# Token numbers through a TensorE transpose, dense products of ones in TensorE's pauses, and redone orders in a one-core decoder layer

**Trace summary.** How to read it: one execution, slowest core, us unless ns; L and a number is a source line. 1 busy time by engine, 2 the same in 40 slices (tenths; PEclk the granted TensorE clock), 3 DMA queues, 4 the chain that set the end, 5 groups by cost and what they waited for, 6 DMA issues and landing times.

```text
span 167.8 us, 3785 instructions
## 1 busy us (share of the span) xinstructions
PE 148.3 (88%) x1307; PEld 105.9 (63%) x1307; DVE 114.6 (68%) x289; ACT 92.3 (55%) x157; POOL 50.4 (30%) x98
## 2 busy tenths in 40 slices
PE   7469999899997789999989949999999999999930
PEld 7459495445734379968958746776455865546720
DVE  3629576699978999215543889689469992688730
ACT  0391827999879998037874422345363471456500
POOL 6645887230782000000586030020000300440062
PEclk9955599999969995559999996999999999999996
DMA  4999999700053000000025100000000000020011
GB/s 135 292 214 342 396 266 84 79 0 4 0 70 59 0 6 0 4 0 0 4 33 77 19 0 4 0 2 4 0 2 4 0 0 0 31 94 4 0 63 63
DMA packets 10073, 9.88 MB, mean 59 GB/s; under 512 B 2309, under 2 KB 9349, under 8 KB 10056
## 3 DMA queue, kind: packets, MB, share of 16 engines
q1 hardware_dynamic: 7060, 7.28, 17.9%
q0 software_dynamic: 1536, 2.10, 6.4%
q10 hardware_dynamic: 1460, 0.27, 1.2%
HBM read 8.60 MB, written 1.05 MB: 57 GB/s over the span
## 4 chain that ended last, share of the span: by engine, by line
PE 65%; DVE 10%; POOL 6%; DMA 5%; issue 4%; ACT 4%; ACTq 3%; DVEq 0%; POOLq 0%
PE bank L1885 16%; PE bank L1902 8%; PE bank L1741 6%; DMA ids_sb<-in_ids_dram 5%; PE bank L1854 5%; PE bank L1868 4%; PE bank L1653 3%; PE bank L1598 2%; POOL out_dram L639 2%; PE bank L1687 2%; POOL k_hi L525 2%; PE bank L1688 2%; PE bank L1668 2%; PE bank L1753 2%; DVE stats L1060 2%
## 5 line engine op out<-in xcount | busy, mean ns | idle before, releaser
L533 POOL TENSOR_TENSOR rstd<-var,minus_half 128x4 f32<-128x4 f32 x6 | 6.9, 1146 | 68.1 <-DVE var L1071 68.0
L826 ACT ACTIVATE work<-work 128x512 f16<-128x512 f32 (+1 forms) x24 | 14.4, 609 | 19.1 <-DVE work L1240 18.8
L1240 DVE SCALAR_TENSOR_TENSOR work<-bank,sc,w_st 128x512 f32<-128x512 f32 (+1 forms) x24 | 17.2, 726 | 9.3 <-PE bank L1885 3.0
L818 ACT ACTIVATE w_st<-bank,sc 128x512 f32<-128x512 f32 (+1 forms) x24 | 15.8, 665 | 13.2 <-PE bank L1854 7.0
L1246 DVE TENSOR_TENSOR work<-work 128x512 f16<-128x512 f32 (+1 forms) x24 | 15.5, 664 | 3.7 <-ACT work L826 3.5
L1885 PE MATMUL bank<-ctx_nat,upT 128*128 128x512 f16 x64 | 15.6, 379 | 0.0
L1885 PE MATMUL bank<-ctx_nat,gateT 128*128 128x512 f16 x64 | 15.4, 379 | 0.0
L639 POOL DMA_INDIRECT out_dram<-x_sb,rows_i x8 | 7.9, 984 | 24.5 <-DVE x_sb L1275 23.0
L1902 PE MATMUL bank<-downT,work 128*128 128x256 f16 x128 | 15.2, 273 | 0.0
L1902 PEld LDWEIGHTS bank<-downT,work 128*128 128x128 f16 x128 | 12.3, 98 | 3.0 <-DVE work L1246 0.7
L631 POOL DMA_INDIRECT x_sb<-in_x_dram,rows_i x8 | 13.1, 1633 | 2.9 <-issue 1.8
(11 more groups left out here) (286 smaller groups left out, 319.4 us busy)
## 6 DMA issues: line engine op xcount, KB each, us to landing
work<-in_x_dram SPq DMA_DIRECT2D x2, 512.0 KB, 6.0
ctx_nat<-in_ctx_dram SPq DMA_DIRECT2D x1, 1024.0 KB, 10.2
up_nat<-in_w_up_dram SPq DMA_DIRECT2D x1, 1024.0 KB, 9.3
gate_nat<-in_w_gate_dram SPq DMA_DIRECT2D x1, 1024.0 KB, 11.4
down_nat<-in_w_down_dram SPq DMA_DIRECT2D x1, 1024.0 KB, 10.8
x_sb<-in_proj_b_dram SPq DMA_DIRECT2D x1, 1024.0 KB, 18.4
convw_sb<-in_conv_w_dram SPq DMA_DIRECT2D x1, 576.0 KB, 5.8
w_st<-in_wq_dram ACTq DMA_DIRECT2D x1, 128.0 KB
```

Of the source, the lines that this page charges most:

```text
L818: nc.scalar.activation(silu_sb[:, k % 2, 0:n], src[:, 0:n], ACT.Silu, scale=col["silu_x" if moe else "silu_f"]).then_inc(silu_ready, 1)
L826: nc.scalar.activation(hid_hi[:, k % HID, 0:n], hid[:, k % HID, 0:n], ACT.Copy).then_inc(hidhi_ready, 1)
L1240: stt(hid[:, k % HID, 0:n], src[:, 0:n], col["hid_x" if moe else "hid_f"], silu_sb[:, k % 2, 0:n], ALU.mult, ALU.mult).then_inc(hid_ready, 1)
```

**Old kernel.**

| what | value |
|---|---|
| time, median of 3 | 173.83 us (174.19, 173.83, 168.09) |
| profiled execution, own time | 169.64 us |
| its span in the trace | 167.8 us |
| mean granted TensorE clock | 0.889 of full |
| busy: PE, PEld, DVE | 148.3, 105.9, 114.6 us |
| busy: ACT, POOL | 92.3, 50.4 us |
| chain that ended last, largest shares | PE 65%, DVE 10%, POOL 6%, DMA 5% |

**Task.**

```python
x = x + attn(layernorm(x))       # conv over 3 tokens -> q, k, v of 64; 8 heads; blocks of 16; proj
x = x + experts(layernorm(x))    # expert = min(clip(id, 0, 12499) // 3125, 3); silu(x Wg) * (x Wu) @ Wd
x = x + ffn(layernorm(x))        # ternary w_up, w_gate, w_down of 1024 x 256; silu(up) * gate @ down
```

**Change tried.** Token numbers are loaded by two transfers on SP's queue as rows (8 x 128), turned into numbers on GpSimd, transposed by TensorE and copied by VectorE; before, four transfers on ScalarE's queue wrote single numbers to partitions. The warm-up of twelve fp32 products becomes seven fp16 products of ones with 512 columns, seven more stand ahead of the transpose of token numbers, and three ahead of the first mixed values. The sigmoid table is loaded before the first gate and not at the start. The lists of all engines and the bank plan are redone.

```diff
+        id_rows = sb("id_rows", [8, P], I32)
+        id_rows_f = sb("id_rows_f", [8, P])
-        ids_sb = sb("ids_sb", [P, 8], I32)
+        ids_sb = sb("ids_sb", [P, 8])
...
@@ sync: behind the first half of x and conv_w
+                    for b in range(2):
+                        sp.dma_start(id_rows[4 * b:4 * b + 4, :].rearrange("m (t r) -> m t r", t=2),
+                                     ids.rearrange("m (t b r) -> b m t r", t=2, b=2)[b]).then_inc(dma["ids"], 16)
@@ gpsimd
+            def id_values():
+                pool.wait_ge(dma["ids"], 32)
+                tell(id_rows_ready, nc.gpsimd.tensor_copy(id_rows_f[:, :], id_rows[:, :]))
             def members():
-                pool.wait_ge(dma["ids"], 64)
+                pool.wait_ge(ids_ready, 1)
...
+            slots()
             lanes()
+            earlier()
             identity()
+            halves()
             minus()
-            halves()
-            earlier()
             folds()
+            root(1, 0)
+            id_values()
             counting()
-            root(1, 0)
-            slots()
+            members()
             key_rows()
-            members()
@@ scalar: issues, then the list
-            src = ids.rearrange("m (t b r) -> t b r m", t=2, b=2)
-                for t in range(2):
-                    for b in range(2):
-                        act.dma_start(ids_sb[W * t:W * t + W, :].rearrange("p (m b) -> p b m", b=2)[:, b],
-                                      src[t, b]).then_inc(dma["ids"], 16)
...
-            silu_table()
             conv_norm()
...
-            value_weights()
+            score_norm()
             ctx_norm()
             proj_norm()
-            score_norm()
-            out_weights()
+            keys(0)
             score_weights(0)
-            bias_norm()
-            abs_sum(0)
-            keys(0)
             values(0)
...
             t_high(0, 7)
+            abs_sum(0)
+            abs_sum(1)
+            keys(1)
             abs_sum(2)
...
             sorted_heads(1)
+            silu_table()
             gate_in(0)
@@ vector
+            def id_columns():
+                src = filled(dve, "ids")[:, 0:8].rearrange("p (b m) -> p m b", b=2)
+                nc.vector.tensor_copy(ids_sb[:, :].rearrange("p (m b) -> p m b", b=2), src).then_inc(ids_ready, 1)
...
             normalise(1, 0, range(0, 4))
+            conv_scale()
+            id_columns()
+            conv_high()
             features_low(0, 0)
...
@@ tensor
+            def id_columns():
+                o = begin("ids")
+                pe.wait_ge(id_rows_ready, 1)
+                end("ids", nc.tensor.transpose(o[:, 0:8], id_rows_f[:, :], ident[0:8, 0:8]))
-            def warm_up(n):
+            def dense(o, n):
                 for i in range(n):
-                    mm(bank[7][:, 0:P], ones[:, :], ones[:, :], start=True, stop=True)
+                    mm(o[:, :], ones16[:, :], ones16[:, 0:1].to_broadcast([P, NT]), start=True, stop=True)
+            def keep_warm(name, n):
+                dense(begin(name), n)
+                early.add(name)
...
-                pe.wait_ge(dve_set, 1)
-                warm_up(12)
+                pe.wait_ge(dve_set, 7)
+                dense(bank[7], 7)
                 pe.wait_ge(ident_ready, 1)
             start()
+            keep_warm("ids", 7)
+            id_columns()
+            conv_norm()
             transposes(1, 0)
-            conv_norm()
             weight_transposes("wq", wq_sb, 0)
-            weight_transposes("wv", wv_sb, 2)
             weight_transposes("wk", wk_sb, 1)
             conv_kv(0, range(0, 6))
-            count_places()
...
+            keep_warm(("u", 0, 0), 3)
             mixed_values(0)
             scores(1)
             heads_out(0)
...
```

More of the change, by code:

```diff
@@ L43 @@
 LN_AT = {name: k for k, name in enumerate(LN_ORDER)}
-SCALARS = ("w_pow", "w_inv", "w_scale", "k_scale", "a_pow", "a_inv", "a_scale", "f_ww", "f_scale", "tb_scale",
-           "pow_c", "inv_c", "c_scale", "y_part", "y_bound", "y_pow")
+SCALARS = ("w_pow", "w_inv", "w_scale", "k_scale", "a_pow", "a_inv", "a_scale", "tb_scale", "pow_c", "inv_c",
+           "c_scale", "f_ww", "f_scale", "y_part", "y_bound", "y_pow")
 POOL_SCALARS = ("silu_x", "hid_x", "c2", "y_x", "y_inv", "y_mul", "p_inv", "p_scale", "x_mul", "silu_f",
@@ L240, in decoder_kernel @@
         dve_set = sem("dve_set")
+        id_rows_ready = sem("id_rows_ready")
+        ids_ready = sem("ids_ready")
         below_ready = sem("below_ready")
@@ L326, in decoder_kernel @@
         read_by = {"wqT": [(wT_ready, 2)], "wkT": [(wT_ready, 4)], "norm": [(pw_ready, 1)],
-                   "places": [(places_ready, 2)], "asum": [(pa_ready, 1)], "wvT": [(wT_ready, 6)],
+                   "places": [(places_ready, 2)], "ids": [(ids_ready, 1)], "asum": [(pa_ready, 1)], "wvT": [(wT_ready, 6)],
                    "A0": [(A_hi_ready, 1), (A_ready, 1)],
@@ L362, in decoder_kernel @@
                 read_by["gate", k] = [(hid_ready, k + 1)]
-        uses = ((("tr1", 0, 0), 0), (("tr1", 0, 1), 1), ("norm", 2), ("wqT", 3), ("wvT", 4), ("wkT", 5),
[4 rows of a table removed]
-            (("ctx", 2), 0), ("gsum", 6), (("ctx", 0), 1), (("kv", 1), 7), ("wsum", 6), (("s", 0), 3),
[7 rows of a table removed]
[L376 to L387, removed]
@@ new lines, in decoder_kernel @@
+        uses = (("ids", 0), ("norm", 1), (("tr1", 0, 0), 2), (("tr1", 0, 1), 3), ("wqT", 4), ("wkT", 5),
+            (("kv", 0), 6), ("A0", 7), ("A1", 1), ("asum", 0), (("ctx", 0), 4), ("crow", 2), (("ctx", 2), 5),
+            (("ctx", 3), 3), ("call", 0), ("wvT", 2), (("ctx", 1), 6), (("v", 0), 7), (("q", 0), 0), ("yb", 2),
[10 rows of a table added]
+            (("mup", 0), 3), (("mup", 1), 0), (("proj", 1, 0), 6), (("proj", 1, 1), 2), (("mup", 2), 5),
+            (("mup", 3), 7), (("mdn", 0), 1), (("mdn", 1), 4), (("tr2", 1, 0), 3), (("tr2", 1, 1), 0),
+            (("mdn", 2), 6), (("mup", 4), 2), (("mdn", 3), 5), (("mup", 5), 1), (("mup", 6), 4), (("mup", 7), 3),
+            (("mdn", 4), 7), (("mdn", 5), 0), (("tr3", 0, 0), 6), (("tr3", 0, 1), 2), (("mdn", 7), 5),
+            (("mdn", 6), 1), (("up", 13), 4), (("gate", 9), 7), (("gate", 8), 3), (("up", 9), 0), (("up", 10), 6),
+            (("up", 8), 2), (("gate", 14), 1), (("up", 11), 5), (("gate", 11), 2), (("gate", 10), 0),
+            (("gate", 12), 3), (("down", 0, 0), 7), (("gate", 13), 6), (("up", 14), 5), (("up", 12), 0),
+            (("up", 15), 2), (("down", 0, 1), 0), (("tr3", 1, 0), 4), (("tr3", 1, 1), 3), (("gate", 15), 6),
+            (("up", 20), 5), (("gate", 17), 1), (("gate", 16), 2), (("gate", 20), 4), (("up", 16), 6),
+            (("up", 19), 3), (("up", 17), 6), (("up", 18), 2), (("gate", 19), 6), (("gate", 22), 1),
+            (("gate", 18), 2), (("gate", 21), 7), (("up", 22), 3), (("gate", 23), 0), (("up", 21), 2),
+            (("up", 23), 6), (("down", 1, 0), 5), (("down", 1, 1), 4))
@@ L686, in _ @@
                 act.dma_start(dst[W:W1, :], bsrc.rearrange("h k -> (h k)").unsqueeze(0)).then_inc(dma[name], 16)
-            src = ids.rearrange("m (t b r) -> t b r m", t=2, b=2)
-            with nc.allow_non_contiguous_dma(reason="1024 token numbers"):
-                for t in range(2):
-                    for b in range(2):
-                        act.dma_start(ids_sb[W * t:W * t + W, :].rearrange("p (m b) -> p b m", b=2)[:, b],
-                                      src[t, b]).then_inc(dma["ids"], 16)
             act.wait_ge(dve_set, 1)
@@ L906, in _ @@
             key_weights()
-            value_weights()
+            score_norm()
             ctx_norm()
             proj_norm()
-            score_norm()
-            out_weights()
+            keys(0)
             score_weights(0)
-            bias_norm()
-            abs_sum(0)
-            keys(0)
             values(0)
             score_weights(1)
+            value_weights()
+            ctx_high(0)
+            ctx_high(1)
+            value_tokens(0)
+            ctx_high(2)
+            ctx_high(3)
             queries(0)
-            abs_sum(1)
             features(1, 0)
             features(1, 1)
+            out_weights()
             t_high(0, 0)
@@ L927, in _ @@
             t_high(0, 5)
-            value_tokens(0)
+            bias_norm()
             t_high(0, 6)
             t_high(0, 7)
+            abs_sum(0)
+            abs_sum(1)
+            keys(1)
             abs_sum(2)
[L932 to L937, removed]
-            values(1)
[L939 to L943, removed]
+            queries(1)
+            values(1)
             t_high(1, 0)
             t_high(1, 1)
+            proj_high()
             t_high(1, 2)
+            softmax_exp(0)
             t_high(1, 3)
             t_high(1, 4)
-            transposed_p(0)
+            value_tokens(1)
             t_high(1, 5)
@@ L952, in _ @@
             t_high(1, 7)
-            ff_evac(1)
+            transposed_p(0)
```

(328 more changed lines are left out.)

**Outcome.** Run time went down by 3.8%.

| | before | changed |
|---|---|---|
| time, median of 4 | 171.42 us (168.09 to 174.19) | 162.22 us (161.41 to 162.82) |
| profiled execution, own time | 169.64 us | 162.82 us |
| its span in the trace | 167.8 us | 161.1 us |
| mean granted TensorE clock | 0.889 | 0.922 |

The ratio is 0.9621, with a 95% interval of 0.9533 to 0.971: faster by 3.8%. In this ratio and in the times of the experiments, executions more than 1.5% above the fastest of their kernel are left out (of the four before, 174.19 and 173.83 us), though the rows of two experiments, token numbers and table as before in the changed kernel and all but the orders, are of such executions.

The account below looks back on a forecast made before the run. Up to the end of attention the kernel was taken as a TensorE program often at half speed. From 169.64 us, minus 4, minus 2, minus 2.6, plus 1, gave 162 us, between 155 and 169.

Parts of the forecast that it names:

- 4 us from a held clock at the start: Start of the kernel: weight transposes and first products lose part of their half-speed cost if the clock holds; 4 us in all.
- 2 us from two sums over weights that move behind the keys: Chain before the keys: two sums over weights, read as 2.00 us there, move behind the keys; 2 us saved.
- The change takes these issues and the second table away, so that pass can begin some 2.5 us earlier.: Start: without four token-number transfers (2.97 us) and the second table load, ScalarE's convolution-weights pass begins 2.5 us before its old 9.99.
- 3.3 us from mixed values at full clock, less 0.7 us for three dense products: Mixed values, first 64 pieces at 7.02 us: full clock saves 3.3 us, three dense products cost 0.7; 2.6 us net.
- 1 us back for the moved table load and the work that meets the evictions of attention: Attention, with VectorE and ScalarE nearly always busy: moved table load and work now meeting the evictions lose 1 us.

**Why the prediction held, and where its terms were off.**

**The main cause.** The kernel is faster because, up to the first product of attention, TensorE runs the new order without a pause long enough to lose the clock. That product comes at 27.1 us instead of 33.9, 6.8 us earlier, and the span is 6.7 us shorter. In the profiled executions of the two kernels and of seven edits of them, the time from that product to the end is 132.6 to 136.2 us, 133.9 before and 134.0 after: the gain is made ahead of it. It takes two things at once. With the redone orders alone the kernel took 171.97 us (1.4% slower than before). With everything but the redone orders it took 170.2 us, the same as before within noise, and with the old order's pauses filled with dense products, so that the clock stayed at its upper level up to nearly 60 us, still 168.2 us. Together they take 162.22 us.

**4 us from a held clock at the start, and 2 us from two sums over weights that move behind the keys.** The sum of 6 us was near, measured 6.8 us, but the step that took the two for separate gains failed. Holding the clock in the old order moved the first product of attention only to 32.8 us, 1.1 us earlier. That run's timeline has 5.6 us of filler and waits of TensorE between the first transposes and that product: 3.3 us ahead of the count of places, 1.3 us ahead of the value weights' transposes and the first convolution products, and 1.0 us ahead of attention, behind the sum over the up weights. No run took one of them away alone. The new order without the held clock left the first product at 34.0 us. Only the pair gives 6.8 us.

Inside the new order the held clock can be priced. With the old warm-up of fp32 products the first product of attention came 3.6 us later, and the kernel took 165.25 us, 3.0 us more. With the token numbers loaded by ScalarE and the sigmoid table at the start again it came at 34.1 us and the kernel took 168.1 us; with that kernel's pause filled it came at 29.4 us and the kernel took 165.9 us. So the 4 us were about right there. The 2 us rested on a misread row: the two instructions of 2.00 us are one sum over one weight (1.91 us) and the read of its accumulator. In the kernel before, TensorE waited 0.97 us in all between that sum and the first product of attention, 0.43 us in the row below and 0.54 us ahead of the product itself, so that moving the sum alone could hardly have given 2 us:

```profile
32.32 1.06 PE L1598 MATMUL bank<-ident,ln_sb 128*128 128x128 f32 x8 [0.43 <-DVE A_two L1317]
```

**"The change takes these issues and the second table away, so that pass can begin some 2.5 us earlier."** Right: ScalarE's pass over the convolution weights went from 9.99 to 7.36 us, now set by the transfer of these weights. The prediction left out why this matters so much: the pass ends a pause. With the four transfers back on ScalarE and the table back at the start, and all fourteen dense products kept, TensorE waited 3.29 us for it, the clock fell to its lower level, and no gain clear of noise was left (168.1 us). The dense products work here only because the pause behind them is short, 1.2 us in the changed kernel.

**3.3 us from mixed values at full clock, less 0.7 us for three dense products.** This term was mis-sized. The 64 pieces that the prediction called mixed values are those of the output heads, which begin 5.8 us later than the three dense products, behind the mixed values and the scores. They went from 7.02 to 6.15 us, 0.87 us. The dense products took 0.81 us of TensorE, in a stretch in which it then still waited 0.70 us for VectorE:

```profile
50.57 0.81 PE L1853 MATMUL bank<-ones 128*128 128x512 f16 x3
52.09 1.18 PE L1738 MATMUL bank<-pT_sb,wqT 32*128 32x128 f32 x32 [0.70 <-DVE t_lo L1143]
```

The clock fell between 56 and 58 us although TensorE had not paused since 52.1 us. Whether the 0.87 us are the dense products' doing is not shown.

**1 us back for the moved table load and the work that meets the evictions of attention.** Nothing was given back on the whole: from the first product of attention to the end the kernel took 133.9 us before and 134.0 us after. The moved load made no load more, but fewer. Before, ScalarE loaded tables four times, since the sigmoid table at the start threw out the one for the exponential; the changed kernel loads two. The timeline of the kernel before, then of the changed one:

```profile
7.08 1.28 ACT L694 ACT_TABLE_LOAD   x1 [7.08 <-issue]
...
8.58 1.28 ACT L898 ACT_TABLE_LOAD   x1
...
49.44 1.28 ACT L750 ACT_TABLE_LOAD   x1
...
86.62 1.28 ACT L818 ACT_TABLE_LOAD   x1
```

```profile
4.24 1.28 ACT L701 ACT_TABLE_LOAD   x1 [4.24 <-issue]
...
78.76 1.28 ACT L905 ACT_TABLE_LOAD   x1
```

The page "ScalarE: Activation LUTs" of the Trainium skill, section "What ACT_TABLE_LOAD costs", gives about 1283 ns for the load; the traces agree with 1.28 us. That the two loads fewer brought time behind the first product of attention is not shown: with the old token numbers and table and the pause filled, where four loads stand again, that stretch took 133.8 us. Within it some lead is won and given back, 0.8 us between the first output head (8.0 us earlier) and TensorE's last product (7.2 us earlier). One place where it goes is in TensorE's waits for the experts, 2.4 us before and 4.6 us after (line, released by what: us in total, times, longest; before, then changed):

```profile
PE bank L1868 <- DVE work L1246: 2.4, 2, 2.1
```

```profile
PE bank L1895 <- DVE work L1258: 4.6, 4, 3.5
```

The mis-sized terms nearly cancelled: 0.8 us more than forecast at the start, against 2.6 us at the mixed values that did not come on balance, and 1 us that was not given back. They add up to 6.7 us of span where 7.6 were forecast. That the forecast of 162 us is closer than its parts is luck.

**What to carry to other kernels.**

An order that keeps TensorE free of waits and work that fills its remaining pauses are one change, not two: price them together, and ask at every pause which engine ends it and whether the filler reaches that far. Before pricing a held clock, follow the same stretch at full speed and look for the wait that would end last then. Take one landmark, here the first product of attention, and compare the time up to it and from it on in every run: that tells where a gain is made. Look for table loads in the whole timeline, not only where the code asks for one: a table loaded early can throw out another that has to be loaded again.

**What the runs showed of the hardware.**

With the old fp32 warm-up in the changed kernel TensorE made one pause of 2.45 us, and with the old token numbers and table, behind fourteen dense products, one of 3.29 us. These were followed by the granted clock at its lower level of 1.2 GHz for some 7 and 10 us, and by 2.77 us for six 512-column products that take 1.46 us at the upper level; after the changed kernel's pause of 1.2 us it stayed at 2.4 GHz. Shorter pauses in a row lost it too: with everything but the redone orders TensorE paused for 1.34 and 0.55 us, and the mean granted clock from 12 to 18 us was 0.72. The page "TensorE: Matmul & The Clock Gate" of the Trainium skill, section "HAM oscillation — how this bites in real kernels", describes products that run at the lower clock after each wait for data; the kernel with the 3.29 us pause and the same kernel with it filled agree (first product of attention at 34.1 and 29.4 us).

The first two falls inside the changed kernel came without a pause right ahead of them. From 52.1 us on TensorE was busy throughout, with score products of 16 columns and fp32 products of 64 columns, and still the granted clock went to 0.50 between 56 and 58 us; the last pause before, 0.7 us, had ended 5 us earlier. Ahead of the first fall TensorE had not paused since 8.7 us and ran score products of 16 columns from 37.8 us on; it stopped at 40.6 us, and the mean granted clock from 40 to 41 us is 0.67, where a fall at the stop would give 0.8. What sets this was not tried.

Time at the lower clock is no measure of a kernel by itself: with the old order's pauses filled the mean granted clock was 0.938, above the changed kernel's 0.922, and the kernel took 168.2 us against 162.2.
